# The value bias on VectorE in place of three matmuls per batch, with four engines' orders changed around it

## What was changed

VectorE adds the bias when it moves the value products from PSUM to SBUF (`s_va`, `s_vb`), and ScalarE's relu works in SBUF behind it. Waits for a free `pa` now hang on VectorE's add. The copies of `hsT` and `xnT` go from VectorE to ScalarE. The orders change too: on TensorE the router's products stand behind the scores; on ScalarE the router's exp stands behind `xn`; on VectorE the first half's maximum is taken at the end of the iteration before, and `lgT` stands ahead of the router's and the placing steps; on GpSimd the row copy stands behind the base, and the masked remainder of k between the two scatters.

```diff
@@ TensorE
-                    if d == 0:
-                        mm(o, one_r[:, 0:KP], bv_r[:], start=True, stop=False)
-                    mm(o, ctx_hi[:, u(0), d, c * KP:(c + 1) * KP], wv_hi[:, d, :], start=False, stop=False)
+                    mm(o, ctx_hi[:, u(0), d, c * KP:(c + 1) * KP], wv_hi[:, d, :], start=d == 0, stop=False)
...
-                if static and i == 0:
-                    pe.wait_ge(s_bv, 4)
...
-                if live(3) or live(4):
-                    pe.wait_ge(s_vp_b, i + 1)
-                (prefix and router products, from here to behind the scores)
...
+                if live(3) or live(4):
+                    pe.wait_ge(s_vb, i + 1)
+                (prefix and router products)
...
-                        pe.wait_ge(s_vp_a, i + 1)
+                        pe.wait_ge(s_va, i + 1)
@@ ScalarE
-                if live(3):
-                    act.wait_ge(s_aoT, b(3) + 1)
-                    a(aoT[:, u(3), :], pm[1][:, 0:S], ACT.Copy).then_inc(s_aoT_sb, 1)
                 if live(2):
                     act.wait_ge(s_sub0, b(2) + 1)
                     a(probs[:, 0:8, :], probs[:, 0:8, :], ACT.Exp, scale=float(KPH) ** -0.5).then_inc(s_exp0, 1)
-                if live(0):
-                    act.wait_ge(s_vpa, i + 1)
-                    a(vp[:, u(0), 0:2, :].rearrange("p c n -> p (c n)"), pa[0:KP, 0, :], ACT.Relu).then_inc(s_vp_a, 1)
-                    act.wait_ge(s_vpb, i + 1)
-                    a(vp[:, u(0), 2, :], pa[0:KP, 1, 0:D], ACT.Relu).then_inc(s_vp_b, 1)
+                if live(3):
+                    act.wait_ge(s_aoT, b(3) + 1)
+                    a(aoT[:, u(3), :], pm[1][:, 0:S], ACT.Copy).then_inc(s_aoT_sb, 1)
+                if live(1):
+                    act.wait_ge(s_hsT, b(1) + 1)
+                    a(hsT[:, u(1), :, :].rearrange("p c s -> p (c s)"), pm[0][:, 0:DC * S], ACT.Copy).then_inc(s_hsT_sb, 1)
...
+                if live(0):
+                    act.wait_ge(s_va, i + 1)
+                    a(vp[:, u(0), 0:2, :], vp[:, u(0), 0:2, :], ACT.Relu).then_inc(s_vp_a, 1)
+                    act.wait_ge(s_vb, i + 1)
+                    a(vp[:, u(0), 2, :], vp[:, u(0), 2, :], ACT.Relu).then_inc(s_vp_b, 1)
                 (xn)
+                (the router's exp, which stood ahead of xn)
...
                 (k_hi, q_hi, pT1)
+                if live(-1):
+                    act.wait_ge(s_xnT, i + 2)
+                    a(xnT[:, u(-1), :, :].rearrange("p c s -> p (c s)"), pa[:, 0, 0:DC * S], ACT.Copy).then_inc(s_xnT_sb, 1)
                 (vx, kx_hi)
@@ VectorE
                 if live(2):
-                    largest(0)
                     dve.wait_ge(s_T0, pos(b(2)))
                     subtract(0, s_sub0)
-                (hsT copy)
                 if live(2):
-                    largest(1)
+                    largest(1, 2)
                     dve.wait_ge(s_T1, pos(b(2)))
                     subtract(1, s_sub1)
+                if live(0):
+                    dve.wait_ge(s_vpa, i + 1)
+                    v.tensor_tensor(vp[:, u(0), 0:2, :], pa[0:KP, 0, :].rearrange("p (c n) -> p c n", c=2),
+                                    bv[0:KP, :].unsqueeze(1).broadcast_to([KP, 2, D]), ALU.add).then_inc(s_va, 1)
+                    dve.wait_ge(s_vpb, i + 1)
+                    v.tensor_tensor(vp[:, u(0), 2, :], pa[0:KP, 1, 0:D], bv[0:KP, :], ALU.add).then_inc(s_vb, 1)
                 (stats, mv)
-                (placing of batch i-4; logits of batch i-3; lgT)
+                (lgT; logits of batch i-3; placing of batch i-4)
                 (routing steps, k_lo, q_lo)
-                (xnT copy)
...
                 (x2, stats2, mv2, rden, ao)
+                if live(1):
+                    largest(0, 1)
                 (hs)
@@ GpSimd
-                (row and tok copies, at the head of the iteration)
                 (wait for hs, ctx_lo, att, base)
+                (row and tok copies)
                 (vare, rstd, nmr)
-                    for k in range(2):
-                        g.indirect_dma_start(rows_d[:, :], bass.IndirectOffsetOnAxis(ap=slots[:, w, k:k + 1], axis=0),
-                                             row[:, w, k, :], None).then_inc(s_scat[w], 16)
+                    g.indirect_dma_start(rows_d[:, :], bass.IndirectOffsetOnAxis(ap=slots[:, w, 0:1], axis=0),
+                                         row[:, w, 0, :], None).then_inc(s_scat[w], 16)
                 (kx_lo)
+                if live(4):
+                    g.indirect_dma_start(rows_d[:, :], bass.IndirectOffsetOnAxis(ap=slots[:, w, 1:2], axis=0),
+                                         row[:, w, 1, :], None).then_inc(s_scat[w], 16)
```

More of the change, by code:

```diff
@@ L111, in flamingo_block @@
         bk = sb("bk", [128, DC])
-        bv_r = sb("bv_r", [128, D], F32R)
-        one_r = sb("one_r", [128, KP + 1], F32R)
+        bv = sb("bv", [128, D])
         maskT = sb("maskT", [KP, KC, S])
@@ L188, in flamingo_block @@
         fq_raw = free0[:, 0:DC * D].rearrange("p (c n) -> p c n", c=DC)
[L189 to L192, removed]
         wk = free0[:, 10 * D:12 * D].rearrange("p (c n) -> p c n", c=DC)
@@ L275, in flamingo_block @@
         s_setup = sem("s_setup")
-        s_bv = sem("s_bv")
         s_tanh = sem("s_tanh")
@@ L294, in flamingo_block @@
         s_vpb = sem("s_vpb")
+        s_va = sem("s_va")
+        s_vb = sem("s_vb")
         s_vp_a = sem("s_vp_a")
@@ L608, in iteration @@
                     context_keys(0, wk_hi, ctx_lo, stop=True).then_inc(s_kpa, 1)
-                    pe.wait_ge(s_vp_b, pos(i))
+                    pe.wait_ge(s_vb, pos(i))
                     if live(3):
@@ L702, in iteration @@
                     last.then_inc(s_sc, 1)
+                if live(3) or live(4):
+                    pe.wait_ge(s_vb, i + 1)
+                if live(4):
+                    pe.wait_ge(s_route, route(b(4), R_OH))
+                    mm(pa[:, 1, P_EXP:P_EXP + E], tri[:, :], oh[:, u(4), :], start=True, stop=True)
+                    last = mm(pa[:, 1, P_EXP + E:P_EXP + 2 * E], one[:, :], oh[:, u(4), :], start=True, stop=True)
+                if live(3):
+                    pe.wait_ge(s_aoT_sb, b(3) + 1)
+                    last = mm(pa[0:S, 1, P_RT:P_RT + E], aoT[:, u(3), :], rwf[:, :], start=True, stop=True)
+                if live(3) or live(4):
+                    last.then_inc(s_rt, 1)
                 if live(1):
@@ L861, in _ @@
             last_aoT(X)
-            pe.wait_ge(s_vp_a, B)
+            pe.wait_ge(s_va, B)
             pe.wait_ge(s_avT_sb, X + 1)
@@ L872, in _ @@
             last.then_inc(s_qkv, 1)
-            pe.wait_ge(s_vp_b, B)
+            pe.wait_ge(s_vb, B)
             last_router(X)
@@ L967, in _ @@
             others = [
-                (gates[:], A["gates"], s_gates), (bk[:], A["bk"], s_gates), (bv, A["bv"].partition_broadcast(128), s_gates),
+                (gates[:], A["gates"], s_gates), (bk[:], A["bk"], s_gates), (bv[:], A["bv"].partition_broadcast(128), s_gates),
                 (wq[:], A["wq"].rearrange("(c p) n -> p c n", p=128), s_w), (bq[:], A["bq"], s_w),
@@ L1001, in iteration @@
                     a(kpT[:, u(0), 1, :], pa[:, 1, 0:S2], ACT.Relu, bias=bk[:, 1:2]).then_inc(s_kpT, 1)
+                if live(2):
+                    act.wait_ge(s_sub0, b(2) + 1)
+                    a(probs[:, 0:8, :], probs[:, 0:8, :], ACT.Exp, scale=float(KPH) ** -0.5).then_inc(s_exp0, 1)
                 if live(3):
@@ L1004, in iteration @@
                     a(aoT[:, u(3), :], pm[1][:, 0:S], ACT.Copy).then_inc(s_aoT_sb, 1)
-                if live(2):
-                    act.wait_ge(s_sub0, b(2) + 1)
-                    a(probs[:, 0:8, :], probs[:, 0:8, :], ACT.Exp, scale=float(KPH) ** -0.5).then_inc(s_exp0, 1)
-                if live(0):
-                    act.wait_ge(s_vpa, i + 1)
-                    a(vp[:, u(0), 0:2, :].rearrange("p c n -> p (c n)"), pa[0:KP, 0, :], ACT.Relu).then_inc(s_vp_a, 1)
-                    act.wait_ge(s_vpb, i + 1)
-                    a(vp[:, u(0), 2, :], pa[0:KP, 1, 0:D], ACT.Relu).then_inc(s_vp_b, 1)
+                if live(1):
+                    act.wait_ge(s_hsT, b(1) + 1)
+                    a(hsT[:, u(1), :, :].rearrange("p c s -> p (c s)"), pm[0][:, 0:DC * S], ACT.Copy).then_inc(s_hsT_sb, 1)
                 def query(n):
@@ L1043, in iteration @@
                         .then_inc(s_xn, 1)
+                if live(3):
+                    act.wait_ge(s_route, route(b(3), R_NMX))
+                    a(pe_[:, u(3), :], lg[:, u(3), :], ACT.Exp, bias=nmx[:, u(3), :], scale=1.0,
+                      accum_out=zs[:, u(3), :]).then_inc(s_pe, 1)
                 if live(1):
@@ L1199, in rest_of_setup @@
             def rest_of_setup():
-                v.tensor_scalar(one_r[:], con[:, 0:KP + 1], 0.0, 1.0, ALU.mult, ALU.add)
                 dve.wait_ge(s_gates, 16 * 3)
[L1203 to L1209, removed]
                 dve.wait_ge(s_tanh, 1)
```

(58 more changed lines are left out.)

## The program it belongs to

```python
def _L0_xattn_ref(q, k, v, mask, kernel_q, kernel_k, kernel_v, bias_q, bias_k, bias_v):
    ...
    qp = jax.nn.relu(jnp.einsum('bsd,de->bse', q, Wq) + bias_q)
    kp = jax.nn.relu(jnp.einsum('bsd,de->bse', k, Wk) + bias_k)
    vp = jax.nn.relu(jnp.einsum('bsd,de->bse', v, Wv) + bias_v)
    scores = jax.nn.relu(jnp.einsum('bqe,bke->bqk', qp, kp))
    logits = scores / jnp.sqrt(dk) + mask
    out = jax.nn.relu(jnp.einsum('bqk,bke->bqe', logits, vp))
    return out
...
x = x + jnp.tanh(g_xattn[0]) * _L0_xattn_ref(_layernorm(x, axis=-1), ctx_1024, ctx_1024, mask_1xSxS2_ff0, ...)
x = x + jnp.tanh(g_ffn[0]) * _L0_ffn_ref(_layernorm(x, axis=-1), ...)
```

## Baseline

| | us |
|---|---|
| time, median of 3 runs | 709.2 (707.76 to 710.1) |
| the profiled execution's own time | 709.96 |
| its span | 708.0 |
| TensorE busy | 650.1 (92%) |
| VectorE busy | 484.4 (68%) |
| ScalarE busy | 411.5 (58%) |
| GpSimd busy | 379.9 (54%) |

### Its profile

How to read it: one execution, slowest core, us unless ns; L and a number is a source line. 1 busy time by engine, 2 the same in 40 slices (tenths; PEclk the granted TensorE clock), 3 DMA queues, 4 the chain that set the end, 5 groups by cost and what they waited for, 6 DMA issues and landing times.

```text
span 708.0 us, 20028 instructions
## 1 busy us (share of the span) xinstructions
PE 650.1 (92%) x5705; PEld 583.3 (82%) x5706; DVE 484.4 (68%) x1620; ACT 411.5 (58%) x1029; POOL 379.9 (54%) x583
## 2 busy tenths in 40 slices
PE   1999999999999999999999999988699999999930
PEld 1889998899889989998899899944599999999920
DVE  4257888888888888888888888786243434343456
ACT  2366777777777777777777777644344444444410
POOL 2355667766776677667766776563133333333320
PEclk9999999999999999999999999999899999999975
DMA  7355611211121112111211120025554545454589
GB/s 190 111 185 183 236 37 44 63 35 38 38 63 35 38 38 63 35 38 38 63 35 38 38 63 13 13 71 78 168 191 162 174 162 165 159 172 155 163 237 324
DMA packets 57940, 73.52 MB, mean 104 GB/s; under 512 B 7860, under 2 KB 40498, under 8 KB 57778
## 3 DMA queue, kind: packets, MB, share of 16 engines
q1 hardware_dynamic: 32194, 31.99, 15.8%
q10 hardware_dynamic: 20640, 30.04, 12.6%
q0 software_dynamic: 5072, 11.08, 5.0%
HBM read 39.44 MB, written 17.78 MB: 81 GB/s over the span
## 4 chain that ended last, share of the span: by engine, by line
PE 90%; DMA 4%; issue 1%; ACT 1%; DVE 1%; ACTq 1%; POOL 1%; SPq 0%; POOLq 0%; DVEq 0%
PE sc L957 15%; PE pa L594 10%; PE pa L944 8%; PE sc L664 7%; PE pm L700 6%; PE pm L731 6%; PE pm L554 5%; PE pm L708 4%; PE pa L748 4%; PE sc L571 4%; PE pa L639 3%; PE pa L637 3%; PE pa L638 3%; DMA w<-y_d 3%; PE pm L710 2%; PE pa L636 2%
## 5 line engine op out<-in xcount | busy, mean ns | idle before, releaser
L1158 ACT ACTIVATE pT<-pa,b1T 128x128 f32<-128x128 f32 x252 | 72.0, 368 | 105.3 <-PE pa L944 105.3
L1734 POOL DMA_INDIRECT y_d<-vp,kpT x63 | 61.9, 982 | 122.1 <-DVE vp L1578 116.7
L957 PE MATMUL sc<-w,pT 128*128 x504 | 119.2, 380 | 0.0
L957 PEld LDWEIGHTS sc<-w,pT 128*128 128x128 f32 x504 | 91.1, 191 | 9.8
L1573 DVE TENSOR_TENSOR vp<-sc,b 128x256 f32<-128x256 f32 x63 | 26.7, 424 | 95.7 <-PE sc L957 95.7
L1669 POOL TENSOR_SCALAR kx_lo<-k_lo,con 128x112 fp32r<-128x112 f32 x124 | 68.8, 568 | 8.3 <-DVE k_lo L1322 7.1
L944 PEld LDWEIGHTS pa<-pT,w 128*128 128x128 f32 x504 | 67.6, 196 | 4.8 <-issue 1.7
L1660 POOL DMA_INDIRECT rows_d<-row,slots x56 | 55.6, 994 | 29.7 <-issue 24.8
L944 PE MATMUL pa<-pT,w 128*128 128x128 f32 x504 | 68.4, 280 | 1.0 <-DVE pT L1569 0.6
L1242 DVE TENSOR_TENSOR pT<-sc,mx 112x896 f32<-112x896 f32 x60 | 65.5, 1091 | 2.9
L1235 DVE TENSOR_REDUCE mx<-sc 112x8 f32<-112x896 f32 x60 | 64.9, 1081 | 0.5
(11 more groups left out here) (286 smaller groups left out, 1654.1 us busy)
## 6 DMA issues: line engine op xcount, KB each, us to landing
w<-w ACTq DMA_DIRECT2D x60, 256.0 KB
ctx_in<-in_ctx SPq DMA_DIRECT2D x32, 375.0 KB, 3.1
w<-in_w ACTq DMA_DIRECT2D x4, 2048.0 KB, 10.4
kpT<-rows_d SPq DMA_DIRECT2D x63, 65.0 KB
xs<-in_x SPq DMA_DIRECT2D x32, 112.0 KB, 2.0
w<-y_d SPq DMA_DIRECT2D x16, 224.0 KB, 4.7
out<-xb ACTq DMA_DIRECT2D x16, 224.0 KB, 4.3
rows_d<-zrow SPq DMA_DIRECT2D x8, 260.0 KB, 4.5
```

The costliest lines, as they stand in the source:

```text
L957: last = mm(pt[:, v1, 0:D], hT[:, v1, f, :], w2[:, bass.ds(e, 1), f, :].rearrange("p o f -> p (o f)"), start=f == 0, stop=f == FC - 1)
L1158: last = a(hT[:, v, f, :], pa[:, v, f * TILE:(f + 1) * TILE], ACT.Gelu, bias=b1T[:, bass.ds(e, 1), f:f + 1].rearrange("p o f -> p (o f)"))
```

## Timing with the edit

The edit saved 0.8% of the run time.

| | before | after |
|---|---|---|
| time, median, us | 708.82 | 703.25 (702.15 to 703.91) |
| ratio, 95% interval | | 0.992 (0.9901 to 0.9939) |
| the profiled execution: time; span, us | 709.96; 708.0 | 702.15; 700.2 |
| busy TensorE, VectorE, ScalarE, GpSimd, us | 650.1, 484.4, 411.5, 379.9 | 640.2, 479.0, 424.7, 380.1 |

The kernel is faster by 5.6 us, 0.8%. The two profiled executions lie 7.8 us apart, as the one of before is from the slow end of its runs and the one of after the fastest of its own.

The account below looks back on a forecast made before the run. The prediction took TensorE's own instruction stream to bound the batch loop, about 14.1 us per batch. From 709.2 us it took 11.5 for removed matmuls and added 4.8 for a new wait: 702.5 us, range 696 to 712.

Parts of the forecast that it names:

- TensorE sets the pace, and a matmul costs the distance between starts: Batch loop: TensorE, busy 99.35 us of 100, sets the pace; each removed matmul saves 0.12 us, the distance between starts.
- Three matmuls in 32 batches, 11.5 us, all on the path: Batch loop on TensorE: removing three bias matmuls per batch in 32 batches saves 11.5 us, all on the path.
- VectorE's two adds, 0.68 and 0.41 us, cost nothing by themselves: VectorE, each batch: adds of 512 and 256 columns take about 0.68 and 0.41 us; its unfilled period makes them free.
- VectorE was to gain 0.33 us per batch: VectorE's busy total: two adds come, two copies returning 0.76 us leave, so it rises by 0.33 us per batch.
- ScalarE was to gain 0.7: ScalarE's busy total: rises by about 0.7 us per batch, costing nothing because ScalarE does not fill its period.
- A new wait at TensorE's value product, 0.15 us in every batch, 4.8 us: TensorE's value product waits for late vx: 0.1 to 0.3 us, eating 3 to 8 us; 0.15 us, or 4.8, taken.
- the six VectorE steps: Six short VectorE steps hang on the router's exp, expected about 1 us later, and come before q_lo.
- the chain: Router's exp, VectorE steps, q_lo, then vx, also behind the moved xnT copy; TensorE's value product waits for vx.

## Looking back

### Why the forecast came out as it did

**The main cause of the 5.6 us is the TensorE time of the three removed matmuls, less what the added work and the new orders take back.** With the bias matmuls left out of the kernel before and nothing else changed, it takes 699.16 us against 708.89: 9.7 us (its result lacks the value bias). The changed kernel takes 703.25, so moving the bias and the copies to other engines and changing the orders costs 4.1 us. With three matmuls of the same size put back into the changed kernel it takes 711.33 us, 2.4 us more than before the change: orders, adds and copies together bring no gain of their own. The forecast was 702.5 us. That it came within 0.8 us is in part luck: its gain of 11.5 us was 1.8 too large and its loss of 4.8 us stood for a wait that did not come.

**TensorE sets the pace, and a matmul costs the distance between starts.** Right. The forecast took 0.12 us, the distance from one matmul's start to the next's, and not the 0.28 us of the row. An iteration of the loop fell from 14.03 to 13.68 us, by 0.35, which is three times 0.12. By the duration it would have been 0.84. The Trainium skill, in "Trainium Kernel Development and Optimization", section "Performance Expectations", calls matmul busy time a bad metric for how close a kernel is to roofline, because matmuls are pipelined. The trace agrees on the overlap, with rows of 0.28 us that start 0.12 us apart.

**Three matmuls in 32 batches, 11.5 us, all on the path.** The term that was too large: 9.7 us with the matmuls left out. Over 28 iterations of the loop the trace shows 395.38 - 385.64 = 9.74 us, which is the full rate, 0.35 each. The start and the end of the kernel together give nothing more. The start was 1.21 us shorter with the matmuls left out (55.82 against 57.03 us), but over eight kernels it took 54.93 to 57.03, and 55.92 with three matmuls put back into the changed kernel, so a gain there isn't resolved. From the transpose of `ao` in the last iteration to the experts' first matmul it took 51.86 us against 50.88. Sixteen matmuls that stand there, and that the chain that ended last goes through, took 3.09 us at a granted clock of 0.50 (the 1.2 GHz level), against 1.92 before at 1.00. The forecast had no term for the clock.

Such a fall of the clock, for about 3.4 us, stands behind that transpose in five of the six profiled executions that lack the three matmuls, and in neither of the two that have them. In the changed kernel the sixteen matmuls take 3.30 us and the stretch 52.52. Why it falls isn't shown: TensorE had been idle for 1.29 us just ahead of these matmuls before the change and with the matmuls left out alike, and for 1.78 in the changed kernel but also for 1.79 in the sixth execution, where the clock stayed at 1.00.

**VectorE's two adds, 0.68 and 0.41 us, cost nothing by themselves.** The sizes were right, 680 and 414 ns. The totals were not: VectorE was to gain 0.33 us per batch and lost 0.18 (335.76 to 330.76 us over 28 iterations), as some of its other steps took less where they now stand (`hs` 406 ns against 469); why they did isn't shown. ScalarE was to gain 0.7 and gained 0.41 (290.36 to 301.95), as its rows overlap too. VectorE is at 85 us of 100, before and after, and its total sets nothing. ScalarE rose from 73 to 78 us of 100. Its total sets nothing either, but the place of one copy does.

**A new wait at TensorE's value product, 0.15 us in every batch, 4.8 us.** This step failed in its place and its rhythm; only its size was near what everything besides the removed matmuls costs, 4.1 us, and that is luck. It also had slips of arithmetic: `vx` ready at 263.1 to 263.3 against an arrival at 262.9 is a wait of 0.2 to 0.4 us and not 0.1 to 0.3, and 0.3 us in 32 batches is 9.6 us and not 8. The value product stood 8.68 us behind the mark of the iteration (the transpose of `ao`) and stands at 8.33 now, 0.35 earlier: it waits for nothing new. The router's exp did fall back by 1 us against the mark, but before the change the six VectorE steps had not followed it at once: they stood behind `lgT` and began 0.85 us after the exp's start (260.18 against 259.33), and now `lgT` is done earlier and they begin 0.42 us after it (256.23 against 255.81). So `q_lo` began only 0.17 us later against the mark, and `vx` 0.11 us earlier than before. The rows, before and then after, of iterations whose marks stand at 254.56 and 250.07:

```profile
259.76 0.51 DVE L1295 SCALAR_TENSOR_TENSOR lgT<-pm,maskT 125x336 f32<-125x336 f32 x1 [0.47 <-PE pm L700]
260.18 0.15 DVE L1307 TENSOR_REDUCE m<-pe_ 112x1 f32<-112x8 f32 x1
...
262.67 0.27 ACT L1055 ACTIVATE vx<-pm 112x128 f32<-112x128 f32 x1
```

```profile
254.60 0.51 DVE L1265 SCALAR_TENSOR_TENSOR lgT<-pm,maskT 125x336 f32<-125x336 f32 x1 [0.68 <-PE pm L678]
...
256.23 0.16 DVE L1298 TENSOR_REDUCE m<-pe_ 112x1 f32<-112x8 f32 x1 [0.27 <-ACT pe_ L1036]
...
258.07 0.28 ACT L1052 ACTIVATE vx<-pm 112x128 f32<-112x128 f32 x1
```

The forecast had taken absolute times of one iteration and moved them one by one, without moving what VectorE had done in between.

**What stands in its place: the turn of the loop.** The body holds two iterations. In one of them TensorE passes the loop's end, and then its next scores start a nearly fixed time after ScalarE's `avT` copy ends: 1.03 to 1.05 us before the change, 1.03 to 1.09 after it, 1.02 to 1.06 with the matmuls left out, 1.03 to 1.09 with the matmuls put back, and 1.02 to 1.06 with the copy moved ahead of the `att` relu. In the other iteration the scores stand 0.31 us behind the transposes that read `avT`, whenever the copy ended (0.62 to 0.81 us ahead of them). The reading that fits is that TensorE's stream must take the wait for `avT`, two transposes and the way back to the top of the body before it can hand on more work, and at the turn this, and not the array, is what lasts. It is so before the change as well (14.27 against 14.03 us) but then the copy followed TensorE closely: it started 0.07 us behind the end of the value product that it reads. In the changed kernel it starts 0.24 us behind, 0.17 later, so the turn costs 0.42 instead of 0.24 us, in 11 turns about 2 us. With the `avT` copy put ahead of the `att` relu on ScalarE, and nothing else changed, the turning iteration falls from 14.10 to 13.96 us and the kernel takes 701.15 us, 2.1 us less, of which the trace shows 1.16 in the 28 iterations (386.56 against 387.72). The Trainium skill, in "Advanced Engine Details and Errata", section "Control Flow Timing", states about 108 ns for a compare-and-branch. No run here measures the branch by itself; the 1.03 us hold the release, the transposes, register steps and any fetch too.

**Why the copy came late.** ScalarE's queue goes `xnT`, `vx`, four `kx_hi`, `att`, `avT`. The forecast named both things that hold `vx`: the moved `xnT` copy and `q_lo`. They end together. With the `xnT` copy back on VectorE alone `vx` starts at 7.95 us behind the mark instead of 8.00, with `q_lo` two steps earlier alone at 7.99, and with both at 7.76, where the turning iteration takes 13.91 to 13.96 us and the kernel 702.3. The forecast was right about the chain and wrong about the instruction of TensorE that would wait for it.

**What stays open.** About 2 of the 4.1 us are the turn, and from the first to the last transpose of `ao` the traces show no more than these (387.72 against 385.64 us). The other 2 us are in the medians and not in the two profiled executions (702.15 and 700.02 us), of which the first is the fastest and the second the slowest of its kernel. The clock behind the loop may have a part in it: with the matmuls left out, two executions with a mean granted clock of 0.977 and 0.978 took 698.5 and 698.8 us, two with 0.974 and 0.975 took 699.5 and 700.0, and the changed kernel's four had 0.973 to 0.975. In the changed kernel the maximum that now stands ahead of `hs` also keeps TensorE idle for 1.78 instead of 1.29 us behind the loop. Against the kernel with only the matmuls left out, the one with the `avT` copy first has 0.9 us more in this stretch (386.56 against 385.64), in some iterations ahead of the steady state; the start and the end of the kernel differ by up to 2 us each between profiled executions.

### What to carry to other kernels

Price a removed matmul by the distance between starts, and multiply it by the iterations in which TensorE sets the pace; look at the start and the end of the kernel apart, by their chain and their granted clock. When work moves to an engine with room to spare, follow its queue down to each result that another engine's stream waits for just ahead of a branch: here a copy that came 0.17 us late cost nothing inside the loop's body and 0.17 us at each turn. Where a result waits for two others, take one away only after looking when the other ends.

### What the runs showed of the hardware that was not expected

- TensorE, at 99% busy, loses 0.24 us at each turn of its loop in the kernel before. From the end of the copy that TensorE last waits for to the first matmul of the next body it took 1.02 to 1.09 us in all eight kernels (1.13 and 1.14 at two first turns), with two transposes in between, against 0.79 us (250.60 to 251.39) in the kernel before, and 0.62 to 0.64 in the changed one, where no turn lies between and TensorE's own work is the limit.
- A VectorE add that reads PSUM and writes SBUF took 680 ns for 512 columns and 414 ns for 256, on the line through a 1,092 ns subtraction of 896 columns and a 379 ns copy of 224.
- Behind the loop, where TensorE has pauses, its granted clock fell to 0.50 for about 3.4 us in five of the six profiled executions without the three matmuls and in neither of the two with them. Sixteen matmuls took 3.09 or 3.30 us in it instead of 1.92.
